# The end of six local-attention layers in another order on five engines, with eight unused products and other semaphore initialisation at the start

**Trace summary.** The page is one execution under the profiler, slowest core; times in us unless marked ns, Lnnn a source line. Parts: engine busy times, 40 slices in busy tenths (PEclk is TensorE's granted clock), DMA queues, the critical chain, the costliest instruction groups (busy, mean ns, idle before and its releaser), DMA issues.

```text
span 2427.6 us, 60848 instructions
## 1 busy us (share of the span) xinstructions
PE 2350.2 (97%) x25488; PEld 1423.9 (59%) x25488; DVE 1884.5 (78%) x3376; ACT 1487.6 (61%) x2142; POOL 1195.7 (49%) x932
## 2 busy tenths in 40 slices
PE   7998999999999999999999999988899999999998
PEld 6785666666666666666666666645555555455443
DVE  6889899999999999999999989957866766445222
ACT  3344666666666666666666666643476777566443
POOL 2336777777777777777777777721211111101000
PEclk9999999999999999999999999988999999999999
DMA  3000000000000000000000100002010100120110
GB/s 127 9 8 6 2 2 28 10 8 7 28 11 8 7 28 11 13 2 28 11 13 3 35 2 11 2 4 87 10 41 6 41 33 15 55 85 30 36 43 22
DMA packets 36183, 56.29 MB, mean 23 GB/s; under 512 B 6397, under 2 KB 20869, under 8 KB 35657
## 3 DMA queue, kind: packets, MB, share of 16 engines
q1 hardware_dynamic: 35912, 52.40, 6.8%
HBM read 51.19 MB, written 1.19 MB: 22 GB/s over the span
## 4 chain that ended last, share of the span: by engine, by line
PE 72%; DVE 19%; ACT 4%; issue 3%; POOL 1%; DVEq 0%; POOLq 0%; ACTq 0%
PE w L1607 9%; PE w L1597 9%; PE w L676 6%; PE w L657 6%; PE w L667 5%; DVE turned L1147 4%; PE w L427 4%; PE py L697 4%; PE w L721 3%; PE w L750 3%; DVE norm L1154 2%; PE w L731 2%; PE pt L780 2%; PE py L784 2%; PE w L1690 2%
## 5 line engine op out<-in xcount | busy, mean ns | idle before, releaser
L438 ACT ACTIVATE prob<-logit 128x512 f32<-128x512 f32 x224 | 137.7, 631 | 285.2 <-DVE logit L446 285.2
L1597 PE MATMUL w<-qT,m_fc 128*128 128x512 f32 x544 | 267.6, 604 | 0.4 <-ACT turned L1856 0.4
L1332 POOL TENSOR_TENSOR straight_odd<-straight_odd,turned 128x1024 f32<-128x1024 f32 x96 | 226.7, 2371 | 65.5 <-DVE turned L1147 65.5
L468 POOL TENSOR_TENSOR prob<-prob,rden 128x1024 f32<-128x1024 f32 x112 | 213.8, 1909 | 90.2 <-DVE rden L457 90.2
L1147 DVE TENSOR_TENSOR turned<-w,rot 128x512 f32<-128x512 f32 x384 | 245.5, 681 | 0.0
L1332 POOL TENSOR_TENSOR straight<-straight,turned 128x1024 f32<-128x1024 f32 x96 | 226.7, 2372 | 36.1 <-DVE turned L1147 36.1
L1326 POOL TENSOR_TENSOR straight_odd<-straight_odd,rnorms 128x1024 f32<-128x1024 f32 x96 | 180.7, 1903 | 118.2 <-DVE rnorms L1168 118.2
L1154 DVE TENSOR_REDUCE norm<-sq 128x16 f32<-128x1024 f32 x192 | 224.2, 1209 | 0.0
L487 POOL TENSOR_TENSOR fresh_roots<-fresh_means,eps 128x1 f32<-128x1 f32 x64 | 12.3, 192 | 393.0 <-DVE fresh_means L475 393.0
L1326 POOL TENSOR_TENSOR straight<-straight,rnorms 128x1024 f32<-128x1024 f32 x96 | 180.7, 1903 | 43.0 <-DVE rnorms L1168 43.0
L676 PE MATMUL w<-b_wqkv,m_proj 128*128 128x512 f32 x384 | 190.4, 618 | 2.1 <-DVE logit L446 2.1
(11 more groups left out here) (285 smaller groups left out, 5332.6 us busy)
## 6 DMA issues: line engine op xcount, KB each, us to landing
b_wqkv<-gates SPq DMA_DIRECT2D x64, 256.0 KB, 3.7
b_wqkv<-in_b_wqkv SPq DMA_DIRECT2D x18, 512.0 KB, 3.6
ctxT<-in_ctxT SPq DMA_DIRECT2D x64, 64.0 KB, 1.8
b_wo<-in_b_wo SPq DMA_DIRECT2D x6, 512.0 KB, 3.7
m_fc<-in_m_fc SPq DMA_DIRECT2D x1, 2304.0 KB, 8.8
m_proj<-in_m_proj SPq DMA_DIRECT2D x1, 2304.0 KB, 12.8
m_fc<-in_m_fc SPq DMA_DIRECT2D x8, 256.0 KB, 3.8
m_proj<-in_m_proj SPq DMA_DIRECT2D x8, 256.0 KB, 3.7
```

The costliest lines, as they stand in the source:

```text
L468: pool.tensor_tensor(flat, flat, k.rden[:, s, :, None].broadcast_to([P, HEADS, SEQ]), ALU.mult).then_inc(k.prob_ready, 1)
L1332: pool.tensor_tensor(k.straights[s][:, i, :, :], k.straights[s][:, i, :, :], k.turned[:, i, :, :], ALU.add).then_inc(added, 1)
L1597: pe.matmul(claim(("hidden", J, c)), k.m_fc[:, x, c * P:(c + 1) * P], k.m_xT[:, q, :], start=True, stop=True).then_inc(k.ring_full, 1)
```

**Old kernel.**

| | before |
|---|---|
| median of 3 runs | 2427.15 us (2426.22 to 2431.37) |
| profiled execution | 2429.43 us, span 2427.6 us |
| mean granted TensorE clock | 0.988 |
| busy: PE / PEld / DVE / ACT / POOL | 97% / 59% / 78% / 61% / 49% |

**Task.**

```python
x = x + _L0_xattn_ref(_layernorm(x), ctx, mask, ...)      # 16 heads of 64, keys and values from the context
x = x + _L0_ffn_ref(_layernorm(x), ...)                   # six local layers:
    for i in range(6):
        x = attn_layer(shift_tokens(x), ...) + x           # 16 heads, window 32, rotary
        x = ffn_layer(shift_tokens(x), ...) + x            # a * gelu(gate) @ W2
x = x + _L1_xattn_ref(_layernorm(x), ctx, ...)            # 16 heads of 8
x = x + _L1_ffn_ref(_layernorm(x), ...)                   # one fp8-rounded product
x = x + _L2_xattn_ref(...);  x = x + _L2_ffn_ref(...)      # nine experts of 512 (one shared)
x = x + _L3_xattn_ref(...);  x = x + _L3_ffn_ref(...)      # eight experts of 512
```

**Modification.** At the start, the counts are raised by TensorE and ScalarE, half each; TensorE runs eight 128x128 products of the identity into a bank that nobody reads, before anything else; for the first tile alone the next tile's rows are turned ahead of the keys, and in the third step the scores go ahead of the turned probabilities.

At the end of the local layers, TensorE turns the last tile's probabilities and does its attention before quad 0 is turned back and before the second hidden chunk; the output rows of the last pair come before the third hidden chunk; the output of quad `LAST - 1` and the turning back of quad 1 move into slot 0; the whole output of quad `LAST` moves from slot 2 into slot 1; quad 2 is turned back in slot 2 and no longer in slot 0. Quads 2 and 3 are turned back through bank `w0`, quads 0 and 1 through `w1`. VectorE, ScalarE and the waits follow. `pe.matmul` and the other calls are those shown above.

```diff
--- before.py
+++ after.py
@@ -367,13 +367,13 @@
         def _(pe):
-            for s, first in primed[0::4]:
+            for s, first in primed[0::2]:
                 pe.sem_inc(s, first)
...
         def _(act):
-            for s, first in primed[1::4]:
+            for s, first in primed[1::2]:
                 act.sem_inc(s, first)
@@ -383,7 +383,7 @@
         def _(pool):
-            gpsimd_program(nc, pool, k, primed[2::4] + primed[3::4])
+            gpsimd_program(nc, pool, k)
@@ -552,7 +552,7 @@
-    w = k.w0 if q == QUADS - 1 else k.w1
+    w = (k.w1, k.w1, k.w0, k.w0)[q]
     return w[:, 0:256], w[:, 512:768]
@@ -802,7 +802,9 @@
             pe.wait_ge(k.shifted, FIRST + STEPS)
-        elif q < QUADS - 1:
+        elif q == 2:
+            pe.wait_ge(k.z_fed, ALL_QUADS)
+        else:
             pe.wait_ge(k.back_added, q)
@@ -853,32 +855,35 @@
         quad_turn(LAST - 1)
-        turn_out(0)
+        turn_probs(STEPS - 1, False)
         end_hidden(LAST - 1, 0)
-        turn_probs(STEPS - 1, False)
-        end_hidden(LAST - 1, 1)
         pe.wait_ge(k.pT_ready, FIRST + STEPS)
         attend_tensor(pe, k, (STEPS - 1) % 2, k.w2).then_inc(k.o_psum, 1)
-        turn_out(1)
-        end_hidden(LAST - 1, 2)
+        turn_out(0)
+        end_hidden(LAST - 1, 1)
         rows(STEPS // 2 - 1, STEPS + 2)
         rows_end(STEPS // 2 - 1)
-        end_output(LAST - 1)
+        end_hidden(LAST - 1, 2)
         end_in()
-    def in_slot(u):
-
-        if u == 0:
-            turn_out(2)
+    def in_slot(u, place):
+
+        if (u, place) == (0, "end"):
+            end_output(LAST - 1)
+            turn_out(1)
+        if (u, place) == (1, "scores"):
             end_turn()
-        if u == 1:
+        if (u, place) == (1, "end"):
             for c in range(3):
                 end_hidden(LAST, c)
-        if u == 2:
             end_output(LAST)
-        if u == 3:
+        if (u, place) == (2, "end"):
+            turn_out(2)
+        if (u, place) == (3, "end"):
             turn_out(3)
+    for i in range(8):
+        pe.matmul(k.w2[:, 0:P], k.ident[:, :], k.ident[:, :], start=True, stop=True)
     turn_x(-TILES)
@@ -901,6 +906,8 @@
             values(g - 1)
+        if g == -TILES:
+            turn_x(g + 1)
         if is_cross(g):
@@ -909,7 +916,7 @@
             rows(p, g)
-        if is_cross(g + 1) and g >= -TILES:
+        if is_cross(g + 1) and g > -TILES:
             turn_x(g + 1)
@@ -919,7 +926,7 @@
             hidden(hid, 1, g)
-        if before2:
+        if before2 and g != 2 - TILES:
             turn_probs(g - 2, before)
@@ -929,6 +936,8 @@
             cross_scores(g - 1)
+        if g == 2 - TILES:
+            turn_probs(g - 2, before)
         if hid is not None:
@@ -995,25 +1004,25 @@
         unshift(0)
+        turned_probs(g)
         gelu(LAST - 1, 0)
-        turned_probs(g)
+        outputs(g)
         gelu(LAST - 1, 1)
-        outputs(g)
         unshift(1)
...
-    def in_slot(u, work):
-
-        if u == 0 and not work:
+    def in_slot(u, place):
+
+        if (u, place) == (0, "front"):
+            quad_normalise(LAST)
+        if (u, place) == (1, "turned x"):
+            affine(LAST)
             unshift(2)
-        if u == 0 and work:
-            quad_normalise(LAST)
-            affine(LAST)
-        if u == 1 and work:
+        if (u, place) == (1, "front"):
             for c in range(3):
...
             act.preload_act_table_set("natural_log_exp_and_others")
-        if u == 3 and not work:
+        if (u, place) == (2, "front"):
             unshift(3)
@@ -1044,10 +1053,12 @@
             act.copy(k.v2[:, 1 - s, :, :], k.w2[:, :]).then_inc(k.v_ready, 1)
+        if g == -TILES:
+            turned_x(g + 1)
         if is_cross(g):
...
             act.copy(k.kT[:, s, :, :], k.w1[:, :]).then_inc(k.kT_ready, 1)
-        if is_cross(g + 1):
+        if is_cross(g + 1) and g > -TILES:
             turned_x(g + 1)
@@ -1223,30 +1234,30 @@
         fed(LAST - 2, k.py)
+        gate(LAST - 1, 0)
         add_back(0)
         first_stats(0)
-        gate(LAST - 1, 0)
+        dve.wait_ge(k.o_psum, FIRST + STEPS)
+        dve.memset(k.end.hid[64:P, 2, :], 1.0)
         first_normalise()
...
         gate(LAST - 1, 1)
-        dve.wait_ge(k.o_psum, FIRST + STEPS)
-        dve.memset(k.end.hid[64:P, 2, :], 1.0)
-        add_back(1)
-        gate(LAST - 1, 2)
         dve.wait_ge(k.row_psum, p + 1)
...
         quad_stats(LAST)
-        fed(LAST - 1, k.end.lines)
+        gate(LAST - 1, 2)
...
         if u == 0:
-            add_back(2)
+            fed(LAST - 1, k.end.lines)
+            add_back(1)
         if u == 1:
...
                 gate(LAST, c)
+            fed(LAST, k.end.lines)
         if u == 2:
-            fed(LAST, k.end.lines)
+            add_back(2)
         if u == 3:
@@ -1683,7 +1694,7 @@
         else:
-            pe.wait_ge(k.back_added, QUADS - 1)
+            pe.wait_ge(k.back_added, 2)
         for b in range(2):
@@ -1749,6 +1760,7 @@
             scores(before[2])
+        layers_in_slot(u, "scores")
         if work:
@@ -1758,7 +1770,7 @@
             turn_quantised(PRODUCT_AT[u])
-        layers_in_slot(u)
+        layers_in_slot(u, "end")
         if u > END_SLOTS:
@@ -1918,10 +1930,10 @@
             gelu(job, 3)
-        layers_in_slot(u, False)
+        layers_in_slot(u, "turned x")
         if work:
             front(work[0], work[2])
-        layers_in_slot(u, True)
+        layers_in_slot(u, "front")
         if u < LEAD:
@@ -2343,7 +2355,7 @@
-def gpsimd_program(nc, pool, k, primed):
+def gpsimd_program(nc, pool, k):
     pool.memset(k.ident[:, :], 0.0).then_inc(k.powers, 1)
@@ -2353,8 +2365,6 @@
     pool.tensor_copy(k.ident16[:, :], k.ident[:, :]).then_inc(k.consts, 1)
-    for s, first in primed:
-        pool.sem_inc(s, first)
     layers_gpsimd(pool, k)
```

**After the run.** The kernel needs nearly the same time, 0.36% less.

| | before | changed |
|---|---|---|
| median, 6 runs each | 2427.63 us (2426.22 to 2431.37) | 2419.11 us (2415.48 to 2424.93) |
| ratio | | 0.9964, 95% interval 0.9952 to 0.9975 |
| profiled execution | 2429.43 us, span 2427.6 us, clock 0.988 | 2424.93 us, span 2423.1 us, clock 0.988 |

The kernel is 8.5 us faster. The profiled execution of the changed kernel is its slowest of six; the granted clock of the six lies between 0.988 and 0.993, and the times follow it.

A forecast was written before the change was run, and what follows sets the result against it. The prediction took the kernel as bound by TensorE nearly everywhere; 2.5 us from the start and 6 us from the end of the local layers sum to 8.5 us, 2427.15 to 2418.6 us, range 2412 to 2424.5 us.

The forecast's parts named there:

- the idle products save 1.7 us and cost 0.8 us: Ahead of the first queries: eight idle products use up the slow stretch (1.7 us won) but delay the first transpose (0.8 lost).
- GpSimd's wait goes, 0.9 us: At the start: the first statistics no longer wait for GpSimd raising counts; first normalised tile about 0.9 us sooner.
- the turned rows ahead of the keys, 1.16 us: At the start: turning the rows ahead of the keys removes the second queries' wait of 1.16 us.
- the scores ahead of the probabilities, an estimated 0.5 us: At the start: putting the scores ahead of the turned probabilities gives an estimated 0.5 us.
- two of three waits go, 4.0 us: End of the local layers: of TensorE's idle 2.89, 1.86 and 2.14 us before three turn-outs, the last two go, 4.0 us.
- The first wait: End of the local layers: the 2.89 us idle stretch stays, waiting for GpSimd's scaling, as does the slow clock after it.
- slot 1's scores come some 5 us sooner: End of the local layers: slot 1's first scores, at 1625.24 us before, come some 5 us sooner.
- the last output gives about 2 us: Last output, 4.50 us in slot 2: in slot 1 partly under the softmax, maybe at full clock, for about 2 us.
- The rival: Strongest no-gain case: VectorE ends every wait, slot 1's output runs at low clock: 2424 us; 2428 if idle products delay the start.

**Why the prediction was right, and which of its steps were not.**

The total was right: 2418.6 us were forecast and 2419.1 us measured. That it came so close is in good part luck. The start was forecast at 2.5 us and gave 2.9 us, but through something that was not in the sum. The terms listed for it add up to 3.5 us (0.9 for GpSimd, 1.7 less 0.8 for the idle products, 1.16 and 0.5); the 2.5 us leave one of the 0.9 us out, without a word. The end was forecast at 6 us and gave 3.2 us (0.7 to 5.6) when it was changed alone.

**The main cause.** The 8.5 us come from two places. At the start, TensorE no longer stops for a late block of its instructions: the step of the first cross attention in which it stood takes 11.78 instead of 15.62 us. With the edits of the start alone the kernel took 0.9988 of the time before (2.9 us less, 0.7 to 5.3). At the end of the local layers, TensorE waits less before slot 1 of the second pipeline: from the last transpose of quad `LAST - 1` (below, the quad turn) to slot 1's first scores it took 25.3 us in one profile and 24.2 us in another, before 29.8 us, and the waits listed further down are 3.0 us shorter. With the edits of the end alone the kernel took 0.9987 of the time before.

The two do not simply add up in what was measured. On the chip where the halves ran, the whole change took 0.9952 of the time before, 11.7 us less (7.5 to 15.6), against 6.1 us for the halves together. With the end alone, three of ten executions took 2419 to 2422 us and seven took 2427 to 2428 us; with both, nine of ten took 2415 to 2421 us and one 2425 us. So with the edits of the start in place, nearly every execution kept the gain of the end, and without them three of ten did. The seven slower ones had the lower mean clock (0.987 and 0.988 against 0.990 and 0.991), but only one of the three fast ones has a trace, so where the slower ones lose the time is not shown.

**Start: the idle products save 1.7 us and cost 0.8 us. Wrong.** By themselves they cost. The first queries did fall from 3.75 to 2.02 us, but the products took 3.75 us, and TensorE came to them only at 6.27 us. With the products left out, the changed kernel was 1.17 us further ahead at the 6th transpose of normalised rows (51.62 against 52.79 us). What they won was somewhere else. TensorE's program comes in blocks of instructions, and before, one block passed only at 57.5 to 58 us. TensorE stood 1.92 us in the middle of a run of equal products, the clock then fell to the lower level, 1.2 GHz (granted clock 0.50 from 62 to 64 us), and the way from the 6th to the 7th transpose took 15.62 instead of 11.78 us, 3.84 us more. The changed kernel has 50 more entries in front (32 of the products, 18 counts), a block passed at 50 to 50.5 us, and the gap was gone. That it is the place in the stream is shown twice: without the products the gap came back (2.96 us), 18 entries earlier in the program than before, just the 18 counts; and in the kernel before, thirteen tiny products in front and nothing else took the gap away, 15.62 us becoming 11.78 us, although the 6th transpose came 2.7 us later. That kernel as a whole was no faster (ratio 1.0004), as the products cost most of what they won.

Why the block was late is open. The DMA engines were 97% busy with the first layer's weights at that moment, and they look like the cause. But the kernel before has two more such stops, of 0.49 us at 83.9 us and of 1.65 us at 199.7 us, with the DMA engines 0 to 4% busy. All three come in or right behind the short products of an attention, which use up the stream fast (94 passes with their weight loads in 1.6 us, and 128 in 2.2 us). No run separates the two, and the load may have made the first stop longer. The Trainium skill, Runtime: NRT & Kernel Launch, section Instruction fetch mechanics, says that instructions arrive in 16 KiB blocks over the sequencer's own DMA queue while the engine runs on, and that crossing a block is mostly hidden. The trace agrees on the size (205 packets, 3.36 MB, 16 KB each) and that it is mostly hidden: with 205 blocks, these three stops are the only ones of over 0.3 us in the whole execution in which TensorE waited for nothing that the profile shows. Three times it was not hidden, twice of them with the DMA engines nearly idle.

**Start: GpSimd's wait goes, 0.9 us. Wrong for the time.** The normalised tile did come 0.8 us sooner (4.58 against 5.38 us). But TensorE, which was to use it, was itself still raising counts: 36 instead of 18. Without the idle products its first transpose came at 6.43 us, 0.6 us later than before (5.84 us). The forecast moved work off one engine and did not price it on the next. TensorE started at 3.52 us with 18 counts (in the kernel with the thirteen tiny products) and at 6.27 us with 36, an estimated 0.15 us each.

**Start: the turned rows ahead of the keys, 1.16 us. Held as a wait,** and swallowed: the second queries follow without a wait but 0.86 us later than before, behind the idle products.

**Start: the scores ahead of the probabilities, an estimated 0.5 us. Right in direction, too small:** from the 4th to the 5th transpose of normalised rows it took 13.26 instead of 14.43 us, 1.17 us less. Before, TensorE stood 2.06 us in one piece for the scaled probabilities and then had 0.50 of the clock from 31 to 34 us; after, it stood twice for 1.1 us and had 1.00 there. The waits were no shorter in sum; what was saved was the clock behind them.

**End: two of three waits go, 4.0 us. Right for these two, but others came.** The waits before slot 1's scores were 2.89, 1.86, 2.14 and 1.67 us, and are 3.11, 0.69 and 1.77 us: 3.0 us less. The 0.69 and 1.77 us, both for VectorE, were not in the sum. The way from the quad turn to slot 1's scores became 4.5 to 5.6 us shorter all the same; the turning back of quad 2, about 0.7 us, has left it, and the rest is not broken down by any run. The first wait stayed as forecast, and so did the slow products behind it (1.97 us for the turned probabilities, 1.04 us at full clock).

**End: slot 1's scores come some 5 us sooner. Too small as a total:** they came 8.05 us sooner in the first profile, 3.6 us of it the lead at the quad turn.

**End: the last output gives about 2 us. Wrong for the time.** The output itself took 2.84 instead of 4.70 us. It made slot 1 to 2 longer by 1.5 us (15.60 against 14.11 us) and slot 2 to 3 shorter by 3.3 us (9.13 against 12.46 us). Then slot 3 to 4 went from 9.29 to 13.56 us. The low clock level that had lain over the big output in slot 2 (before: 0.50 from 1640 to 1648 us) now lay over slot 3 (0.50 from 1640 to 1652 us). From slot 1 to slot 5 it took 45.3 us before and 47.7 and 44.6 us in the two profiles of the changed kernel: 2.4 us lost in one, 0.7 us won in the other. That the clock makes slot 3 long was shown by filling slot 2's waits with two idle products: the granted clock stayed at 1.00 through slot 3, slot 3 to 4 took 8.81 us, and the kernel took 2417.7 us, 0.9948 of before, where the changed kernel had 0.9964 and 0.9952 (no clear gain in all). The Trainium skill, TensorE: Matmul & The Clock Gate, section What's actually happening, gives TensorE's activity gate two levels, 1.2 and 2.4 GHz, the lower one for the idle state; the stretches here agree (0.50 and 1.00, and values between only where a stretch holds a change).

**The rival** had VectorE at the end of every wait, the output in slot 1 at the low level, and 2424 to 2428 us. The median and the output did not go that way. But VectorE does end the new waits (0.69 and 1.77 us before slot 1, 0.84 us ahead of the last output) and one that neither kernel lost, 1.93 us ahead of slot 4's scores, for quad 3 added back; and the changed kernel's slowest execution took 2424.9 us.

What stays open: why the instruction block is late; why an execution of the changed kernel falls to the low level after that 1.93 us wait and another does not (9.36 and 6.59 us for the same slot), and so where a given execution lands between 2415 and 2425 us; and whether the edits of the start help the end or the difference is chance, since the upper ends of the halves' intervals (5.3 and 5.6 us, 10.9 together) reach into the interval of the whole (7.5 to 15.6 us).

**What to carry to other kernels.**

When an engine stops in the middle of a run of equal instructions with nothing to wait for, look at the instruction queue's packets, at what the DMA engines were carrying, and at how many instructions the engine had just used up: here one late block cost 1.9 us of standing and as much again in clock, and an edit that only shifted the stream removed it (and cost nearly as much itself). Look for a second stop of the same kind before naming the cause; here two others, with idle DMA engines, leave the obvious cause unproven. A change in front of a program can move time far behind it, and an experiment that undoes it should be read step by step in the trace and not by its total. When halves are measured alone, measure the whole beside them, and look at all executions and not at the median alone. And a wait of TensorE is priced with the clock behind it: taking a wait out of one slot gave little as long as the next short waits still brought the low level, which then fell on whatever work came next.

**What was not expected of the hardware.**

TensorE stopped for a late instruction block with the DMA engines nearly idle (0.49 and 1.65 us, DMA share 0.00 to 0.04), not only while they were full (1.92 us). At the start of the program a product of 8 columns took about as long as one of 128: 26 passes in 5.69 us (219 ns each) against 16 passes in 3.75 us (234 ns each), both with a weight load of 128 columns in front of each pass; both are near the pace of the low level (1.97 us for eight passes of 128 columns), though the clock's row reads 1.00 there. Raising a count cost TensorE an estimated 0.15 us (from 3.52 us with 18 to 6.27 us with 36, the start of its first product). And the same 1.93 us of standing was followed by the lower clock level in one execution and not in another of the same kernel.
